# The SiLU gate of an attention kernel, by a hyperbolic tangent in place of an exponential and a reciprocal

### What does this kernel compute?

```python
# x: (4, 1024, 128) float32; H = 16 heads of 64
def reference(x, Wq, bq, Wk, bk, Wv, bv, proj, kernel, bias, a, b):
    xn = layernorm(x)
    # causal attention
    q = einsum('bse,hde->bhsd', xn, Wq) + bq       # k and v alike
    scores = where(causal, -inf, einsum('bhsd,bhtd->bhst', q, k) / 8)
    att = softmax(scores) / 8
    s = einsum('bhst,bhtd->bhsd', att, v) -> (b, s, 1024) @ proj
    # the gate
    w = int4_quantized(kernel)
    g = silu(xn @ w + bias + (xn @ a) @ b)
    return x + s * g
```

### Which lines change?

With y the gate's input, silu(y) = y * (1 + tanh(y/2)) / 2. Before, the gate is y * 1/(1 + exp(-max(y, -87))). After it, ACT computes tanh(y/2) and, once that is written, a copy of it plus 1; POOL multiplies by y; and the half goes into a scalar, `v_half`, made once, that DVE's `out` uses in place of `v_unscale`. POOL's `g_low` and `g_den` and DVE's `g_div` are gone. `g_tanh` has the place that `g_exp` had in the order, and all other places are kept.

```diff
--- before.py
+++ after.py
@@ -43,7 +43,6 @@
 TINY = 1.0e-34
 TINY_ROW = 1.0e-15
 GAIN = 32.0
-G_LOW = -87.0
 
 
 UNITS = B * HP
@@ -82,7 +81,7 @@
             15.21, 17.12, 18.31, 18.31, 19.98),
         "qk": (-20.8, -19.38, -15.39, -14.51),
         "zT_copy": (18.65, 26.3),
-        "g_exp": (24.19,),
+        "g_tanh": (24.19,),
     },
     "dve": {
         "max": (-9.38, -8.18, -7.69, -7.5, -7.43, -5.88, -5.74, -4.28, -4.28, -4.05, -3.88, -3.3, -3.25, -3.22,
@@ -92,15 +91,12 @@
         "neg_max": (-2.98, 3.89),
         "g_y": (20.3,),
         "out": (29.71,),
-        "g_div": (25.22,),
     },
     "pool": {
         "score": (0.34, 0.7, 0.7, 1.08, 8.3, 8.54, 8.63, 8.63, 10.25, 10.47, 12.59, 13.27, 13.84, 16.68, 16.68,
             16.68, 16.68, 17.41, 17.59, 18.46),
         "split": (0.83, 2.82, 3.42, 6.94, 6.94, 8.03, 8.43, 10.51, 11.53, 12.95, 13.67, 14.26, 15.2, 16.57, 17.25,
             17.39, 18.35, 18.35, 19.28, 20.48),
-        "g_low": (23.04,),
-        "g_den": (27.64,),
         "g_silu": (30.29,),
         "out": (48.38,),
     },
@@ -262,7 +258,7 @@
         V2 = sb("V2", [P, 2, T, 2 * QUAD, D], F16)
         wv_all = sb("wv_all", [P, HP, E])
         v_max = sb("v_max", [P, 4])
-        v_scale, v_unscale = sb("v_scale", [P, 1]), sb("v_unscale", [P, 1])
+        v_scale, v_unscale, v_half = sb("v_scale", [P, 1]), sb("v_unscale", [P, 1]), sb("v_half", [P, 1])
         probs = sb("probs", [P, SLOTS, HALF])
 
         p_hi = sb("p_hi", [P, PART_SLOTS, P + HALF], F16)
@@ -279,10 +275,7 @@
         gw_hi = sb("gw_hi", [P, P], F32R)
         gw_lo = sb("gw_lo", [P, P], F32R)
         g_bias = sb("g_bias", [P, P])[:, :]
-        g_exp = sb("g_exp", [P, P])
-        g_den = sb("g_den", [P, P])
-        g_div = sb("g_div", [P, P])
-        g_low = sb("g_low", [P, P])
+        g_tanh = sb("g_tanh", [P, P])
         gate_sb = sb("gate_sb", [P, 2, P])
 
         stats = sb("stats", [P, B * T, 6])
@@ -324,7 +317,7 @@
         w_hi_ready = sem("w_hi_ready", 1)
         wv_hi_ready = sem("wv_hi_ready", 1)
         xT_hi_ready = sem("xT_hi_ready", 2 * B)
-        g_exp_ready = sem("g_exp_ready", 1)
+        g_tanh_ready = sem("g_tanh_ready", 2)
 
         w_max_ready = sem("w_max_ready", 1)
         w_prod_ready = sem("w_prod_ready", 1)
@@ -347,13 +340,10 @@
         xT_lo_ready = sem("xT_lo_ready", 2 * B)
         gk_used = sem("gk_used", 4)
         g_y_ready = sem("g_y_ready", 1)
-        g_div_ready = sem("g_div_ready", 1)
         gate_set = sem("gate_set", 1)
 
         masked_ready = sem("masked_ready", 2 * len(MASKED))
         p_lo_ready = sem("p_lo_ready", 2 * NPC)
-        g_low_ready = sem("g_low_ready", 1)
-        g_den_ready = sem("g_den_ready", 1)
 
         qH_filled = sem("qH_filled", 4, weight=16)
         kH_filled = sem("kH_filled", 4, weight=16)
@@ -532,20 +522,10 @@
                                        ).then_inc(s["score_scaled"], 1)
                     pool.wait_ge(s["score_scaled"], 2 * (u + 1))
                     inc(pool.tensor_tensor(out=w_scale[:, 1:2], in0=w_prod[:, u % 2, 0:1], in1=w_rec[:, 2:3], op=ALU.mult), w_scale_ready)
-                elif kind == "g_low":
-
-                    wait(pool, g_y_ready, u, 1)
-                    wait(pool, g_exp_ready, u, 0)
-                    inc(pool.tensor_scalar(g_low[:, :], gate_sb[:, par, :], G_LOW, None, ALU.max), g_low_ready)
-                elif kind == "g_den":
-
-                    wait(pool, g_exp_ready, u, 1)
-                    wait(pool, g_div_ready, u, 0)
-                    inc(pool.tensor_scalar(g_den[:, :], g_exp[:, :], 1.0, None, ALU.add), g_den_ready)
                 elif kind == "g_silu":
 
-                    wait(pool, g_div_ready, u, 1)
-                    inc(pool.tensor_tensor(out=gate_sb[:, par, :], in0=gate_sb[:, par, :], in1=g_div[:, :], op=ALU.mult), gate_set)
+                    wait(pool, g_tanh_ready, u, 2)
+                    inc(pool.tensor_tensor(out=gate_sb[:, par, :], in0=g_tanh[:, :], in1=gate_sb[:, par, :], op=ALU.mult), gate_set)
                 elif kind == "out":
 
                     wait(pool, gated, u, 1)
@@ -656,11 +636,13 @@
                     wait(act, turn_ready[kind], u, n + 1)
                     inc(nc.scalar.activation(xT_hi[:, n % 4 * HALF:(n % 4 + 1) * HALF], turn_bank(turn)[:, :], ACT.Copy),
                         xT_hi_ready)
-                elif kind == "g_exp":
-
-                    wait(act, g_low_ready, u, 1)
-                    wait(act, g_den_ready, u, 0)
-                    inc(nc.scalar.activation(g_exp[:, :], g_low[:, :], ACT.Exp, scale=-1.0), g_exp_ready)
+                elif kind == "g_tanh":
+
+                    wait(act, g_y_ready, u, 1)
+                    wait(act, gate_set, u, 0)
+                    inc(nc.scalar.activation(g_tanh[:, :], gate_sb[:, par, :], ACT.Tanh, scale=0.5), g_tanh_ready)
+                    wait(act, g_tanh_ready, u, 1)
+                    inc(nc.scalar.activation(g_tanh[:, :], g_tanh[:, :], ACT.Copy, bias=1.0), g_tanh_ready)
 
             run("act", item)
 
@@ -842,6 +824,7 @@
                                                 ALU.mult, ALU.max), v_bound_used)
                     wait(dve, v_bound_used, u, 2)
                     then(nc.vector.reciprocal(v_scale[:, 0:1], v_unscale[:, 0:1]))
+                    then(nc.vector.tensor_scalar(v_half[:, 0:1], v_unscale[:, 0:1], 0.5, None, ALU.mult))
 
                     nc.vector.tensor_scalar(bv_col[:, :], bv_col[:, :], v_scale[:, 0:1], 1.0 / SCALE, ALU.mult, ALU.mult
                                             ).then_inc(s["v_scaled"], 1)
@@ -868,7 +851,7 @@
 
                     wait(dve, out_written[par], u // 2, 0)
                     inc(nc.vector.scalar_tensor_tensor(out=out_sb[:, par, :], in0=turn_bank(("proj", u, 0))[:, 0:E],
-                                                       scalar=v_unscale[:, 0:1], in1=gate_sb[:, par, :], op0=ALU.mult,
+                                                       scalar=v_half[:, 0:1], in1=gate_sb[:, par, :], op0=ALU.mult,
                                                        op1=ALU.mult), gated)
                 elif kind == "w":
                     wait(dve, w_hi_ready, u, 1)
@@ -890,10 +873,6 @@
                     wait(dve, gated, u - 1, 0)
                     inc(nc.vector.tensor_tensor(out=gate_sb[:, par, :], in0=turn_bank(("gate", u, 0))[:, 0:P], in1=g_bias,
                                                 op=ALU.add), g_y_ready)
-                elif kind == "g_div":
-
-                    wait(dve, g_den_ready, u, 1)
-                    inc(nc.vector.reciprocal(g_div[:, :], g_den[:, :]), g_div_ready)
 
             run("dve", item)
```

### What did one profiled run look like?

How to read it: one execution, slowest core, us unless ns; L and a number is a source line. 1 busy time by engine, 2 the same in 40 slices (tenths; PEclk the granted TensorE clock), 3 DMA queues, 4 the chain that set the end, 5 groups by cost and what they waited for, 6 DMA issues and landing times.

```text
span 992.9 us, 32073 instructions
## 1 busy us (share of the span) xinstructions
PE 921.3 (93%) x11578; PEld 652.6 (66%) x11578; DVE 726.1 (73%) x2173; ACT 904.9 (91%) x1683; POOL 878.8 (89%) x1236
## 2 busy tenths in 40 slices
PE   3799997999999998999999999899999999999996
PEld 2467665676667666667776666667776676766664
DVE  5888775877777785777787787587777777867661
ACT  1499997999999998999999999799999999999995
POOL 2089999999999999999999899999999999999996
PEclk9999999999999999999999999999999999999997
DMA  4322311222121322121222322122221212222200
GB/s 107 70 69 68 71 39 44 68 69 64 43 64 46 80 68 69 36 66 43 63 68 69 90 55 48 36 69 69 69 65 43 64 43 63 69 68 69 68 6 6
DMA packets 50941, 59.12 MB, mean 60 GB/s; under 512 B 13648, under 2 KB 26208, under 8 KB 50784
## 3 DMA queue, kind: packets, MB, share of 16 engines
q1 hardware_dynamic: 50784, 57.08, 24.6%
HBM read 4.36 MB, written 2.10 MB: 7 GB/s over the span
## 4 chain that ended last, share of the span: by engine, by line
PE 55%; ACT 13%; issue 10%; POOL 9%; DVE 6%; DMA 4%; SPq 3%; ACTq 0%; POOLq 0%; DVEq 0%
PE bank L965 14%; PE bank L934 9%; PE bank L989 8%; PE bank L935 8%; ACT probs L594 6%; POOL p_lo L517 5%; ACT p_hi L605 5%; PE bank L907 4%; PE bank L1024 3%; PE bank L909 3%; PE bank L908 3%; DMA QA<-QH 3%; PE bank L1018 2%; DVE bank L716 2%; SPq L433 2%
## 5 line engine op out<-in xcount | busy, mean ns | idle before, releaser
L517 POOL TENSOR_TENSOR p_lo<-probs,p_hi 128x512 f16<-128x512 f32 (+1 forms) x640 | 671.1, 1066 | 16.9 <-ACT p_hi L605 6.3
L594 ACT ACTIVATE probs<-bank,ln_gain,score_scale 128x512 f32<-128x512 f32 (+1 forms) x640 | 466.9, 753 | 24.8 <-PE bank L935 12.3
L605 ACT ACTIVATE p_hi<-probs 128x512 f16<-128x512 f32 (+1 forms) x640 | 365.9, 610 | 15.0 <-POOL probs L577 14.5
L965 PEld LDWEIGHTS bank<-V,p_hi 128*128 128x128 f16 x5120 | 279.5, 98 | 73.5 <-POOL p_lo L517 7.5
L965 PE MATMUL bank<-V,p_hi 128*128 128x65 f16 (+1 forms) x5120 | 297.1, 194 | 6.3 <-POOL p_lo L517 6.3
L965 PE MATMUL bank<-V,p_lo 128*128 128x65 f16 x2560 | 282.7, 194 | 0.0
L716 DVE CUSTOM_DVE_ANT_0 bank<-bank,causal 128x128 f32<-128x128 f32 (+3 forms) x512 | 248.4, 499 | 37.5 <-PE bank L989 25.6
L934 PE MATMUL bank<-QA,KA 128*128 128x512 f16 (+3 forms) x768 | 239.3, 329 | 24.9 <-ACT probs L594 19.5
L935 PE MATMUL bank<-QB,KB 66*128 66x512 f16 (+3 forms) x768 | 244.4, 328 | 0.0
L965 PEld LDWEIGHTS bank<-V,p_lo 128*128 128x128 f16 x2560 | 235.5, 98 | 0.0
L989 PE MATMUL bank<-KA,QA 128*128 128x512 f16 (+3 forms) x768 | 216.5, 330 | 11.4 <-DMA QA<-QH 9.3
(11 more groups left out here) (128 smaller groups left out, 1070.5 us busy)
## 6 DMA issues: line engine op xcount, KB each, us to landing
QA<-QH SPq DMA_DIRECT2D x128, 128.0 KB, 2.3
KA<-KH SPq DMA_DIRECT2D x64, 128.0 KB, 2.3
KB<-KH SPq DMA_DIRECT2D x64, 128.0 KB, 2.3
KA<-KL SPq DMA_DIRECT2D x64, 128.0 KB, 2.3
QB<-QL SPq DMA_DIRECT2D x64, 128.0 KB, 2.4
out_dram<-out_sb SPq DMA_DIRECT2D x32, 64.0 KB, 1.9
QB<-neg_max SPq DMA_DIRECT2D x126, 2.0 KB
x_sb<-in_L_attn_x_dram SPq DMA_DIRECT2D x3, 512.0 KB, 4.6
```

Source lines behind the costliest of these rows:

```text
L517: inc(pool.tensor_tensor(out=p_lo[:, n % PART_SLOTS, P:P + cols], in0=probs[:, n % SLOTS, 0:cols], in1=p_hi[:, n % PART_SLOTS, P:P + cols] ...
L594: inc(nc.scalar.activation(probs[:, n % SLOTS, 0:cols], score_ps[n % 2][:, 0:cols], ACT.Exp, bias=ln_gain[:, 0:1], scale=score_scale[:, u ...
L605: inc(nc.scalar.activation(p_hi[:, n % PART_SLOTS, P:P + cols], probs[:, n % SLOTS, 0:cols], ACT.Copy), p_hi_ready)
L965: last = mm(dst if v.shape[-1] == D + 1 else dst[:, 0:D], p, v, start=first, stop=x == len(products) - 1 and (j == i or j == i + 1), skip_ ...
```

### What were the times without the change?

| | |
|---|---|
| median of 3 runs | 999.02 us (998.81 to 1002.09) |
| profiled execution, its own time | 994.6 us |
| its span | 992.9 us |
| mean granted TensorE clock | 0.989 |
| busy: PE, DVE, ACT, POOL | 93%, 73%, 91%, 89% |
| busy from 200 to 300 us: PE, DVE, ACT, POOL | 98.56, 76.29, 98.73, 92.88 us |
| busy from 200 to 900 us: PE, DVE, ACT, POOL | 675.54, 526.89, 672.30, 652.64 us |
| chain that ended last, by engine | PE 55%, ACT 13%, issue 10%, POOL 9%, DVE 6%, DMA 4% |

### What did the forecast say?

The prediction took ACT to be at least as tight as TensorE, with POOL third. It summed +13 us of ACT work, -4 us hidden and -3 us of relief to +6 us: 1005.0 us, range 996.0 to 1013.0 us.

### What happened to the run time?

New time over old: 1.0029, so close to no change.

| | kernel before | kernel after |
|---|---|---|
| median of 20 runs | 1000.33 us | 1003.23 us |
| range | 996.24 to 1003.80 us | 1001.41 to 1007.13 us |
| profiled execution, its own time | 994.6 us | 1004.26 us |
| mean granted clock of the profiled execution | 0.989 | 0.984 |

The ratio is 1.0029, with a 95% interval of 1.0017 to 1.0041: the kernel is slower by about 2.9 us. The two profiled executions lie 9.7 us apart, three times as far, because the profile of before fell on one of its fastest executions. 4.4 us of that lie ahead of the first gate activation of ACT (at 83.01 us before and at 87.40 us after): there the profile of the kernel after has TensorE at half of full clock for some 14 us, that of the kernel before for some 3 us. The two profiles are read here for what single stretches take, not for the total.

What follows compares the result with a forecast made beforehand.

Steps and rivals of the forecast that it cites:

- The work on ACT: ACT's gate in each unit: tanh 0.35, handover 0.05, copy 0.20 us, 0.60 in place of 0.20; 13 us over 32 units.
- ACT sets the pace of a quiet unit: Middle of the span: ACT at least as tight as TensorE, 98.73 and 98.56 us of 100 us, POOL third with 92.88.
- What hides of it: ACT's waits of up to 1.2 us for scores hide part of its extra work where TensorE sets the pace, 4 us.
- The relief of POOL: Around each new batch's normalisation: ACT's 9.4 us of waits for p_lo shrink or go; 3 us together with DVE's waits.
- The relief of DVE: Around each new batch's normalisation: DVE's two waits of 5.6 us for g_den shrink or go; 3 us together with ACT's waits.
- The strongest way to the other side: POOL's lateness and DVE stalls at batch boundaries set the pace, ACT's extra falls mostly into idle time: about 993 us.
- The reload of tables: On ACT, a table load for tanh between exponentials: two per unit add 82 us, over 1,050 us; chance 3 in 100.

### Why was the prediction right in its direction, and which of its terms were off?

The prediction took ACT to be at least as tight as TensorE, and so forecast slower: 13 us more work on ACT, less 4 us hidden in its waits for scores, less 3 us of relief on POOL and DVE, +6 us and 1005.0 us. The kernel after took 1003.23 us and the one before 1000.33 us, a ratio of 1.0029 (1.0017 to 1.0041): slower, by half of what was forecast. In what follows, a quiet unit is one of the 32 units of work that holds no preparation of a batch or of weights.

**The main cause is ACT's second instruction.** With that instruction alone added to the kernel before, and all work of POOL and DVE left as it was, the kernel was slower by 0.44% (0.26% to 0.62%), about 4.4 us. With it alone taken out of the kernel after (and so the +1 of the gate left out), the kernel went from 0.29% slower than before to 0.41% faster. And a second such copy in the kernel after cost 1.12% more, about 11 us. That the total is only 2.9 us is the relief of POOL and DVE: without the copy, it makes the kernel some 4 us faster than before.

**The work on ACT: sized right.** The prediction had 0.40 us per unit, and the handover of 0.05 us in it was a guess; it measured 0.03 us. The trace has 0.59 us for tanh and copy, where the exponential held ACT for 0.20 us: 0.39 us, 12.5 us in all. The rise comes from the dependence as much as from the copy. The exponential's tail of 0.15 us was covered by the next instruction, which didn't depend on it; the tanh's is not, as the copy must wait for it.

**ACT sets the pace of a quiet unit: right.** These units took 27.93 us before and 28.24 us after. They took 28.26 us with ACT's instruction alone added to the kernel before, 27.93 us with the copy alone taken out of the kernel after, and 28.60 us with two copies. With POOL's 1.04 us of work there or not, they stayed the same (28.25 and 28.24 us). So they follow ACT's work and nothing else that was changed. Before the change TensorE was as full there as ACT, 27.64 and 27.61 us of 27.93, so that "at least as tight" was true of ACT by a hair.

**What hides of it: the wrong size.** The prediction hid 4 us. With ACT's instruction alone added, 4.4 of the 12.5 us showed, so about 8 us were hidden. Two parts of that can be named. The quiet units themselves show 0.31 of 0.39 us, which hides some 2 us over all. And in the three units in which POOL normalises a batch, ACT has idle time into which its work can fall (3.54 us at a stretch in one of them): 3 times 0.39 us. In the first of them the interval was 35.31 us before and 35.28 us with ACT's instruction added, at the same clock. A further part may go with TensorE's granted clock. Over 28 runs of the kernel before, the mean clock was 0.981; over the 20 of the kernel after it was 0.984, and over 9 runs with ACT's instruction alone added, 0.983. Within those 28 runs of the kernel before, the time fell by 0.8 us for each 0.001 more of clock; an estimate from this puts about 2 us on the clock. No run set the clock by itself, so this part isn't shown to be a cause, nor is it known why the kernels differ in it. With it counted, about 3 of the 8 us stay without a place.

**The relief of POOL: right in its place, too small in size.** Putting POOL's two instructions back into the kernel after raised the ratio from 1.0029 to 1.0072, about 4 us, though two of those six runs were no longer than the kernel after. Putting them back in 12 of 32 units, those around the three normalisations, raised it to 1.0068. With ACT's two instructions and a reciprocal on DVE both present, the ratio was 1.0044 with POOL's two instructions and 1.0003 without, again about 4 us. At the second normalisation the trace shows how: the normalisation holds POOL for 6.3 us, the gate's sum with 1 came right behind it, and ACT stood idle for the p_lo (the low float16 half of the probabilities, which POOL computes) after that. That idle time went from 3.54 to 2.44 us, and at the same clock the unit from 34.28 to 33.05 us. So the 1.07 us that the change takes from POOL are worth their full length there, and nothing in a quiet unit. The first normalisation gives next to nothing back (35.31 us with POOL's two instructions, 35.19 us without, both at a clock of 0.95); there the gate's sum ran on POOL 4 us ahead of the normalisation. At the third the intervals at equal clock are 0.3 to 1.6 us shorter without them. These units thus account for some 1.5 to 3 of the 4 us. With both instructions back in every unit, the profile had a lower clock in two of them (0.95 and 0.91, where the kernel after had 1.00); whether their work brings that about is not shown.

**The relief of DVE: wrong.** The prediction counted DVE's two stalls of 5.6 us, in which it waited for the gate's sum with 1, as part of the gain. They went, but DVE's waits for ACT's `xT_hi` (the transposed new batch) rose from 1.0 to 9.3 us in the same stretch of 700 us: most of the waiting only moved. With a reciprocal put back into DVE's order, waiting for nothing, the kernel after went from 1.0029 to 1.0003, 2.6 us faster. So the removal of DVE's work gave nothing back that these runs can see, and may have cost something. The two intervals (1.0017 to 1.0041 and 0.9987 to 1.0019) overlap a little. Part may be the clock, 0.986 on average in the runs with the reciprocal and 0.984 in those of the kernel after; the cause stays open.

**The sum.** ACT's instruction alone is +4.4 us, POOL's relief -4.3 us and the missing reciprocal +2.6 us, which adds up to +2.7 us, where 2.9 us were measured. The forecast of +6 us is too high because the hidden part was taken too small (4 us for 8). The relief of 3 us stood where the runs show a net of 1.7 us; that it comes near is partly luck, as POOL gave more and DVE's part, counted as a gain, was none. The sum holds the reciprocal's unexplained term. It isn't an exact law either: without the copy, the relief of both engines together measured -4.1 us, where these terms give -1.7 us.

**The strongest way to the other side** had POOL and the boundaries of the batches set the pace, with 993 us. POOL's lateness at the boundaries does count as it said, but there are only three of them, and they gave back some 1.5 to 3 us in all, while ACT's extra work showed in every quiet unit. The reload of tables, given 3 in 100, didn't come: the trace has one load, of 1.28 us, at the start, as before. The Trainium skill's page "ScalarE: Activation LUTs" (Table sets) has exp and tanh in one set, and the trace agrees with its one load.

### What carries over to other kernels?

Before work is moved from one engine to another, take one steady unit from the trace and see which engine is busy for all of it. Of the 0.39 us that this engine was given here, 0.31 us showed in the unit's interval, while a microsecond taken from an engine that is 94% busy showed only in a few units where that engine is late. Even of those three, the one in which the removed work ran ahead of the long instruction showed next to nothing. Price an instruction on ACT by the time from its start to the next one's start, and add what a dependence takes away: here two activations of 0.34 and 0.31 us cost 0.39 us more than one, because the first one's tail could no longer be covered. A second dose of the same cost (the second copy here) shows whether the first was hidden by slack, and whether that slack is used up.

### What did the runs show of the hardware that was not expected?

- Two ACT instructions of 128x128 float32 of which the second reads what the first writes started 0.32 to 0.38 us apart (most of the tanh and copy pairs 0.37 us, copy and second copy 0.34 us), 0.03 us after the first one's end. Where the next instruction doesn't depend on it and was ready, it started 0.19 to 0.22 us after such an instruction's start.
- The mean granted clock of TensorE differed from one series of runs to another by some thousandths: 0.981 over 28 runs of the kernel before, 0.984 over 20 of the kernel after, 0.986 over 11 with the reciprocal put back on DVE. The profile of the kernel before, at 0.989, lies above all of those 28 (0.977 to 0.984). In the profiles the clock went to half of full speed (1.2 of 2.4 GHz) near the start, for some 3 us in the kernel before and some 14 us in the kernel after, and, in some executions, in the units with a normalisation. In the kernel with the reciprocal put back, the second such unit took 33.06 us at a clock of 1.00 and the third 34.75 us at 0.90; in the kernel after the two took 33.05 and 33.06 us, both at 1.00.

```profile
383.19:416.25 33.06, 29.02 (x373) 20.80 (x369) 22.25 (x65) 29.18 (x56) 31.37 (x43) 1.00 0.24 57
615.89:650.64 34.75, 31.65 (x373) 23.41 (x369) 22.35 (x65) 28.84 (x54) 31.36 (x43) 0.90 0.21 49
```
